# A band of probabilities formed on GpSimd and summed on ScalarE in the second top-p step

**Profiler page.** How to read it: one execution, slowest core, us unless ns; L and a number is a source line. 1 busy time by engine, 2 the same in 40 slices (tenths; PEclk the granted TensorE clock), 3 DMA queues, 4 the chain that set the end, 5 groups by cost and what they waited for, 6 DMA issues and landing times.

```text
span 924.2 us, 15368 instructions
## 1 busy us (share of the span) xinstructions
PE 726.4 (79%) x5089; PEld 531.9 (58%) x5091; DVE 677.6 (73%) x2322; ACT 474.3 (51%) x699; POOL 219.6 (24%) x477
## 2 busy tenths in 40 slices
PE   4999999689988438699999897778778697775284
PEld 2455554348877324577777576565446485675153
DVE  6758668704434276888994579999898999996768
ACT  4767677114434215355646375568687495602141
POOL 3302230524555523000000034042241332500000
PEclk9999999679999859899999999788789797897588
DMA  8663000165665320000000000000000003001001
GB/s 163 101 99 66 18 24 1 47 186 160 197 192 176 108 79 1 1 1 1 2 1 1 1 1 2 2 1 1 0 1 1 1 3 92 1 1 30 0 1 45
DMA packets 50436, 41.91 MB, mean 45 GB/s; under 512 B 7376, under 2 KB 48208, under 8 KB 50352
## 3 DMA queue, kind: packets, MB, share of 16 engines
q1 hardware_dynamic: 33136, 21.00, 8.1%
q0 software_dynamic: 11456, 14.62, 7.6%
q10 hardware_dynamic: 5760, 5.27, 2.1%
HBM read 39.69 MB, written 9.57 MB: 53 GB/s over the span
## 4 chain that ended last, share of the span: by engine, by line
DVE 36%; PE 18%; issue 5%; ACT 4%; DVEq 1%; SPq 0%; DMA 0%; POOLq 0%; POOL 0%; ACTq 0%
DVE big L1498 5%; PE bank L1928 4%; DVE cand L1412 3%; PE bank L2020 3%; PE bank L2003 3%; DVE rm L1267 3%; DVE cand L1273 3%; DVE hacc L1407 2%; DVE cand L1432 2%; DVE top L1427 2%; DVE big L1487 2%; DVE big L1484 1%; PE bank L1935 1%; PE bank L1985 1%; ACT big L1760 1%
## 5 line engine op out<-in xcount | busy, mean ns | idle before, releaser
L2003 PE MATMUL bank<-ident,big 128*128 128x128 f32 x512 | 81.4, 309 | 34.9 <-DVEq L1533 26.3
L1760 ACT ACTIVATE big<-bank 128x512 f32<-128x512 f32 x128 | 70.9, 597 | 72.2 <-PE bank L2003 71.9
L2003 PEld LDWEIGHTS bank<-ident,big 128*128 128x128 f32 x512 | 62.5, 156 | 61.9 <-DVEq L1533 27.5
L1935 PE MATMUL bank<-parts,adjT 128*128 128x128 bf16 x1536 | 91.4, 223 | 7.7 <-DVE parts L1259 4.3
L1935 PEld LDWEIGHTS bank<-parts,adjT 128*128 128x128 bf16 x1536 | 89.7, 100 | 10.5 <-issue 6.6
L1928 PE MATMUL bank<-kk,qq 64*128 64x512 f32 x256 | 76.1, 720 | 15.7 <-ACT big L1730 15.6
L1730 ACT ACTIVATE big<-bank,negm 128x2048 f32<-128x2048 f32 x32 | 62.6, 1958 | 49.0 <-DVE fsc L1537 40.6
L1498 DVE SCALAR_TENSOR_TENSOR big<-big,st 128x2048 f32<-128x2048 f32 x32 | 73.9, 2347 | 4.9 <-PE bank L2003 4.9
L365 POOL DMA_INDIRECT ys_scratch<-big,parts x62 | 59.9, 967 | 66.7 <-ACT big L720 51.5
L600 DVE TENSOR_TENSOR big<-big,bank 128x512 f32<-128x512 f32 x31 | 21.3, 687 | 62.4 <-ACT big L738 52.9
L794 PE MATMUL bank<-big,xn 128*128 128x512 f32 x128 | 62.2, 608 | 5.6 <-DVE big L512 5.6
(11 more groups left out here) (355 smaller groups left out, 1469.1 us busy)
## 6 DMA issues: line engine op xcount, KB each, us to landing
big<-in_L_ffn_w_dram SPq DMA_DIRECT2D x93, 128.0 KB
big<-in_adj_dram POOLq DMA_DIRECT2D x8, 512.0 KB, 7.6
big<-xs_scratch ACTq DMA_DIRECT2D x31, 132.0 KB
kk<-in_adj_dram POOLq DMA_DIRECT2D x4, 512.0 KB, 8.1
qq<-in_adj_dram POOLq DMA_DIRECT2D x4, 512.0 KB, 9.9
big<-ys_scratch SPq DMA_DIRECT2D x8, 256.0 KB, 4.7
xs_scratch<-hacc SPq DMA_DIRECT2D x9, 132.0 KB
xs_scratch<-hacc ACTq DMA_DIRECT2D x8, 132.0 KB
```

Source lines behind the costliest of these rows:

```text
L1760: nc.scalar.activation(MT[:, 4 * q:4 * q + 4, s * P:(s + 1) * P], bank[:, 5 + q % 2, :].rearrange("p (j i) -> p j i", j=4), ACT.Copy).then ...
L1935: mm = nc.tensor.matmul(bank[:, b, i * P:(i + 1) * P], adjT[:, jt, t * P:(t + 1) * P], parts[:, k, jt, :], start=(jt == 0 and k == 0), sto ...
L2003: mm = nc.tensor.transpose(bank[:, 5 + q % 2, j * P:(j + 1) * P], mk[:, s, jt * P:(jt + 1) * P], ident[:, :])
```

**Starting point.**

- median of 3 runs: 928.59 us (928.27 to 928.91)
- the profiled execution's own time: 926.07 us
- its span in the trace: 924.2 us
- VectorE busy: 677.6 us (73%)
- TensorE matmul busy: 726.4 us (79%)
- ScalarE busy: 474.3 us (51%)
- GpSimd busy: 219.6 us (24%)
- granted TensorE clock, mean: 0.895
- chain that ended last, by engine: VectorE 36%, TensorE 18%, issue 5%, ScalarE 4%
- a middle group of the second step, 695.3 to 731.2 us: VectorE 34.44 of 35.90 us busy, ScalarE 24.88, GpSimd 11.47

**Reference program.**

```python
def _top_p_attention(X, W1, W2, W3):
    q = X @ W1.T @ W2.T
    k = X @ W3.T
    probs = softmax(q @ k.T, axis=-1)
    idx = argsort(-probs); sp = take_along_axis(probs, idx)
    keep_sorted = cumsum(sp) - sp < 0.9
    A = probs * mask            # mask: keep_sorted put back in place
    return A / A.sum(-1)

for n in range(2):              # STEPS
    A = _top_p_attention(Xa, W1, W2, W3)
    Xf = R @ Xf
    Xa = A @ Xa
    Z = Z + Xf @ U1[n].T + Xa @ U2[n].T
```

**Patch.** In groups 1 to 7 of the second step the band of tile s = 1 is no longer formed on VectorE. GpSimd forms it in two operations over 2048 columns (`lower`), into the buffer of the probabilities of the previous group's second tile (`spare`). It starts once both thresholds of the group are found and VectorE has finished the previous group. VectorE takes the segment maxima from there. ScalarE adds the band up in one pass (`sum_of`). The `exp` of the next group's second tile writes that same buffer, so it now waits for the maxima (`band_read`) and the sum (`summed`). Some semaphores of the first stage are merged into one; that part of the diff is left out.

```diff
+        def spare(g):
+            return prob[:, (g + 1) % 2, 1, :]
...
+                def lower(g):
+
+                    p = prob[:, g % 2, 1, :]
+                    pool.wait_ge(found, 4 * g + 4)
+                    pool.wait_ge(m_ready, NG + g)
+                    nc.gpsimd.tensor_scalar(spare(g), p, bt[:, B_TB + g % 2, 1:2], None, ALU.is_le)
+                    pool.drain()
+                    nc.gpsimd.tensor_tensor(spare(g), spare(g), p, ALU.mult).then_inc(lowered, 1)
...
                     for s in range(G):
                         after_second(g, s)
+                    lower(g)
...
                         for s in range(G):
-                            dve.wait_ge(found, 4 * g + (s + 3 if g else 2 * s + 2))
+                            if g and s:
+                                dve.wait_ge(lowered, g)
+                                lowg = spare(g)
+                            else:
+                                dve.wait_ge(found, 4 * g + (s + 3 if g else 2 * s + 2))
+                                if s:
+                                    since(vc)
+                                v = op(nc.vector.scalar_tensor_tensor(
+                                    out=lowg, in0=prob[:, b, s, :], scalar=bt[:, B_TB + b, s:s + 1], in1=prob[:, b, s, :],
+                                    op0=ALU.is_le, op1=ALU.mult, accum_out=mass[:, b, s:s + 1]))
+                                since(v)
+                            for j in range(NSEG[n] - 1):
+                                vc = op(nc.vector.max(cg[:, s, 8 * j:8 * j + 8], lowg[:, j * SEG:(j + 1) * SEG]))
+                            j = NSEG[n] - 1
+                            w = nc.vector.max(cg[:, s, 8 * j:8 * j + 8], lowg[:, j * SEG:(j + 1) * SEG])
                             if s:
-                                since(vc)
-                            v = op(nc.vector.scalar_tensor_tensor(
-                                out=lowg, in0=prob[:, b, s, :], scalar=bt[:, B_TB + b, s:s + 1], in1=prob[:, b, s, :],
-                                op0=ALU.is_le, op1=ALU.mult, accum_out=S1(Q_, s)))
-                            since(v)
-                            for j in range(NSEG[n]):
-                                vc = op(nc.vector.max(cg[:, s, 8 * j:8 * j + 8], lowg[:, j * SEG:(j + 1) * SEG]))
+                                w.then_inc(band_read, 1)
+                            else:
+                                vc = op(w)
...
-                        op(nc.vector.scalar_tensor_tensor(out=S(FH), in0=Z[:, b, :], scalar=1.0 - TOP_P, in1=S(Q_),
-                                                          op0=ALU.mult, op1=ALU.subtract))
-                        fh = ch.n
+                        dve.wait_ge(band_read, g + 1)
...
+                    else:
+                        if g:
+                            dve.wait_ge(summed, g)
+                        fh = op(nc.vector.scalar_tensor_tensor(out=S(FH), in0=Z[:, b, :], scalar=1.0 - TOP_P,
+                                                               in1=mass[:, b, :], op0=ALU.mult, op1=ALU.subtract))
...
                     if gg >= 2:
                         act.wait_ge(f_ready, gg - 1)
+                    if n and g > 1 and s:
+                        act.wait_ge(band_read, g)
+                        act.wait_ge(summed, g - 1)
...
+                    if g > 1 and (s or k):
+                        act.wait_ge(summed, g - 1)
...
+                def sum_of(g):
+
+                    act.wait_ge(lowered, g)
+                    act.wait_ge(tried, tries(g + 1, 0, 0) + (2 if g + 1 < NG else 0))
+                    nc.scalar.activation(waste1, spare(g), ACT.Copy, accum_out=mass[:, g % 2, 1:2]).then_inc(summed, 1)
...
                     if g + 1 < NG:
                         below(g + 1, 0, 0)
+                    if g and g < NG:
+                        sum_of(g)
+                    if g + 1 < NG:
                         exp(1, g + 1, 1)
                         below(g + 1, 1, 0)
                         below(g + 1, 0, 1)
```

More of the change, by code:

```diff
@@ L178, in build @@
         adj_ld = [sem(f"adj_ld{k}") for k in range(NS)]
-        consts, identities = sem("consts"), sem("identities")
+        consts = sem("consts")
         ach_v, ach_a, ach_p = sem("ach_v"), sem("ach_a"), sem("ach_p")
@@ L255, in zero_tail @@
             zero_rows(eng, bass.ds(at_, SB)).then_inc(zeroed, 16)
-        (ld_g, b_iota, b_upper, ln_ready, xg_ready, xT_done, xT_out, gl_done, l21, e21, oh_ready, rank_done, pos_ready,
+        (ld_g, ln_ready, xg_ready, xT_done, xT_out, gl_done, l21, e21, oh_ready, rank_done, pos_ready,
          block_ready, at_ready, tail_ready, rsum_done, rsum_out, rsum_in) = (sem("b_" + v) for v in (
-             "ld_g", "iota", "upper", "ln_ready", "xg_ready", "xT_done", "xT_out", "gl_done", "l21", "e21", "oh_ready",
+             "ld_g", "ln_ready", "xg_ready", "xT_done", "xT_out", "gl_done", "l21", "e21", "oh_ready",
              "rank_done", "pos_ready", "block_ready", "at_ready", "tail_ready", "rsum_done", "rsum_out",
@@ L262, in build @@
         b_got = [sem(f"b_got{c}") for c in range(NC)]
-        zeros_ready, zeroed = sem("zeros_ready"), sem("zeroed")
+        zeroed = sem("zeroed")
         (t_done, t_out, h_done, sil_done, g_ready, d_done, y_out, b_x) = (sem("b_" + v) for v in (
@@ L328, in _ @@
                     nc.gpsimd.affine_select(out=m[:, :], in_=m[:, :], compare_op=ALU.not_equal, fill=1.0, base=0,
-                                            pattern=[[-1, P]], channel_multiplier=1).then_inc(identities, 1)
+                                            pattern=[[-1, P]], channel_multiplier=1).then_inc(consts, 1)
                 nc.gpsimd.memset(ones[:, :], 1.0).then_inc(consts, 1)
@@ L334, in _ @@
                     load(u)
[L335 to L339, removed]
+                nc.gpsimd.iota(iotai, pattern=[[1, MB]], base=0, channel_multiplier=0).then_inc(consts, 1)
+                nc.gpsimd.iota(toki, pattern=[[P, NT]], base=0, channel_multiplier=1).then_inc(consts, 1)
+                nc.gpsimd.iota(trashi, pattern=[[1, 2]], base=N, channel_multiplier=2).then_inc(consts, 1)
+                nc.gpsimd.memset(tail, 0.0).then_inc(consts, 1)
+                pool.wait_ge(consts, 4)
                 nc.gpsimd.affine_select(out=upper, in_=ones[:, :], compare_op=ALU.is_gt, fill=0.0, base=0,
-                                        pattern=[[1, P]], channel_multiplier=-1).then_inc(b_upper, 1)
-                nc.gpsimd.memset(cum[:, 0, :], 0.0).then_inc(b_upper, 1)
+                                        pattern=[[1, P]], channel_multiplier=-1).then_inc(consts, 1)
+                nc.gpsimd.memset(cum[:, 0, :], 0.0).then_inc(consts, 1)
                 pool.wait_ge(ld_bias, 16)
@@ L520, in _ @@
                         nc.vector.tensor_copy(wT, bank[:, 5, 0:D]).then_inc(wT_out, 1)
-                        dve.wait_ge(b_iota, 3)
-                        dve.wait_ge(zeros_ready, 1)
+                        dve.wait_ge(consts, 7)
+                        dve.wait_ge(consts, 8)
                         ch.mark(nc.vector.tensor_copy(tokf, toki))
@@ L529, in _ @@
                         dve.wait_ge(ld_g, 32)
-                        dve.wait_ge(b_upper, 2)
+                        dve.wait_ge(consts, 10)
                         dve.wait_ge(csum_done, 1)
@@ L836, in rank @@
                     if c == 0:
-                        pe.wait_ge(b_upper, 2)
+                        pe.wait_ge(consts, 10)
                     pe.wait_ge(oh_ready, c + 1)
@@ L847, in rank @@
                     mm.then_inc(rank_done, 1)
-                pe.wait_ge(identities, 2)
+                pe.wait_ge(consts, 2)
                 turn_wn(0)
@@ L863, in _ @@
                         pe.wait_ge(ld_g, 32)
-                        pe.wait_ge(consts, 2)
+                        pe.wait_ge(consts, 4)
                         nc.tensor.matmul(bank[:, 7, 0:E], ones[:, :], gatew, start=True, stop=True).then_inc(csum_done, 1)
@@ L1008, in build @@
         fl = sb("fl", [P, 2 * G])
+        mass = sb("mass", [P, 2, G])
         eq8 = sb("eq8", [P, 2, G, 8])
@@ L1031, in build @@
         (l_done, nm_ready, p_ready, m_ready, f_ready, flags_up, flags_sum, tq_done, mt_out, pv_done, rx_done, rx_added,
-         xa_out, ab_done, ab_rest, ab_part, ab_mid, ab_fin, w_done, sp_done, sp_part, tried, counted, c_ready, found, u_done, u_act,
+         xa_out, ab_done, ab_rest, ab_part, ab_mid, ab_fin, w_done, sp_done, sp_part, tried, counted, lowered, summed,
+         band_read, c_ready, found, u_done, u_act,
          u_dve, add_done) = names(
@@ L1036, in build @@
             "ab_fin", "w_done", "sp_done", "sp_part",
-            "tried", "counted", "c_ready", "found", "u_done", "u_act", "u_dve", "add_done")
+            "tried", "counted", "lowered", "summed", "band_read", "c_ready", "found", "u_done", "u_act", "u_dve", "add_done")
         KB = ((4, 5, 6, 7), (0, 1, 2, 3))
```

**Estimate beforehand.** VectorE was taken to set the pace where the change acts. Four middle groups by 1 us, two by 2.5 and the last by 3.5 gave +12.5, rounded down to +9: 937.5 us, range 924 to 952.

**Effect.** The kernel now needs 1.4% more time.

The changed kernel took 939.46 us (median of 8 runs) against 927.92 us of the kernel before: a ratio of 1.0139, 95% interval 1.011 to 1.0169. That is 11.5 us by the medians and 12.9 us by the ratio. The profiled execution took 938.95 us, its span is 937.2 us. The granted TensorE clock is as before (0.893 against 0.895).

A forecast was written before the change was run, and what follows sets the result against it.

The forecast's parts named there:

- VectorE sets the pace, and 16.4 us is the most there is to gain: Seven groups: VectorE, busy 34.44 of a group's 35.90 us, loses one 2.35 us pass each, at most 16.4 us.
- The band is not ready in time in a middle group: Middle group: GpSimd's second band takes about 12 us from the start of `lower`, so maxima start some 1 us later.
- break-even of 10.8: Group 4: from `lower`'s possible start at about 695.3 us to the old second band's end at 706.1, 10.8 us.
- The 2.35 us on top: Start of `lower`: VectorE's first band, starting with it, costs GpSimd up to 2.35 us more.
- Four middle groups lose 1 us each: Four middle groups: maxima start some 1 us later than before, so each group is 1 us longer.
- Groups 2 and 3 lose 2.5 us each through ScalarE: Groups 2 and 3: the chain of waits runs through ScalarE's copies, about 2.5 us lost in each.
- The last group loses 3.5 us: Group 7: no row maximum in between, so VectorE waits 3 to 4 us more, entered as 3.5.
- The sum: Whole kernel: four middle groups by 1 us, two by 2.5, the last by 3.5, nothing elsewhere: +12.5 us.
- The rounding down for slack: Whole kernel: +12.5 us was lowered to +9 for slack on the way.
- The ring through ScalarE: From `lower` through ScalarE's pass, `exp`, trials and GpSimd's threshold to the next `lower`: 36 us, as long as the group.

**Why the prediction was right, and which of its steps were not.**

**The main cause.** The loss of 1.4% has two parts of about the same size. VectorE's first band of a group (a pass with two inputs in SBUF) and GpSimd's operations hold each other up, and ScalarE's added pass, with the waits of the `exp` for it, delays what follows. In groups 1, 3, 4 and 5 GpSimd's comparison was first: the first band took 4.89 to 5.68 us in place of 2.35, and these 2.6 to 3.3 us are more than the 2.35 us pass that was saved. In groups 2, 6 and 7 VectorE was first: one of the last small steps of the threshold was held behind its pass, GpSimd began the comparison 2.9 to 4.0 us after the group's start, and VectorE waited for the band, 16.9 us in all.

The first part is shown from three sides. With an unused GpSimd comparison added to the kernel before, the first band took 4.89 to 5.68 us in all seven groups and the kernel 1.0149 of its time (the change 1.0139). The same comparison started only behind the first band cost nothing (1.0002). The whole GpSimd part of the change started behind the first band gave 1.0195, since VectorE then waited 35.0 us in all for the band. For the second part: with the second band back on VectorE and only ScalarE's pass and its waits kept, the kernel took 1.0068 of the time before, about half of the loss, and one of GpSimd's last threshold steps came behind VectorE's first band in the same groups 2, 6 and 7, where before it did so in group 7 alone.

The Trainium skill states the contention in "SBUF — State Buffer", section "Who interferes with whom": a VectorE instruction with two SBUF inputs contends with a GpSimd instruction that reads SBUF, and which of them is held is decided by who issued first. By that rule both orders should show here, and both do: VectorE held for 3.3 us in group 4, GpSimd for 2.1 us in group 6. Of VectorE's two-port modes the section says that the other engine fully blocks for the whole instruction. Here the hold was shorter than that: VectorE's pass ended 0.4 us after the 5.48 us comparison, too early to have waited for its end. Whether the two meet in their reads or in their writes, no run here separates.

**VectorE sets the pace, and 16.4 us is the most there is to gain.** Half right. With the second band left out altogether, but ScalarE's sum of it kept, the kernel was 4.7 us faster than before (0.9939), and 10.7 us faster than the kernel with ScalarE's sum and the band on VectorE. In the trace groups 4 to 7 together gained 9.3 us, as much as their four passes. Groups 1 to 3 together gained nothing, since groups 2 and 3 end with a wait for TensorE that grew from 5.1 to 12.0 us. More than half of what the passes are worth pays for ScalarE's side.

**The band is not ready in time in a middle group: 12 us against a break-even of 10.8.** This step failed where it was worked out, in group 4. GpSimd needed 10.28 us there, from 699.09 to 709.37, and VectorE asked for the band at 710.50: it did not wait. The comparison, put at 3 to 5 us, took 5.48 us, the product, put at 6.5 us, took 4.65 us. The 2.35 us on top, which I laid on GpSimd, did not fall on it where GpSimd was first; there VectorE was held instead, for longer. That is where group 4's 1.00 us came from, 3.33 us of hold less 2.35 us saved, and that it equals the 1 us of the forecast is luck. (The 12 us also needed the low end of my 3 to 5 us.) The mechanism of the forecast, a late band and a waiting VectorE, held in groups 2, 6 and 7.

**Four middle groups lose 1 us each.** Groups 1, 4, 5 and 6 lost 0.19, 1.00, 0.27 and 2.65 us, 4.1 in sum. In group 6 the threshold itself came late: its last one-column step missed the start of VectorE's pass by 0.05 us, took 2.33 us, and VectorE then waited 4.71 us for the band.

**Groups 2 and 3 lose 2.5 us each through ScalarE.** Too much: 1.67 and -0.24 us. With the second band back on VectorE and only ScalarE's sum and later `exp` kept, group 2 still lost 1.74 us, and in the chain of that group stands ScalarE's pass of 2 us, which was not in it before. VectorE's 4.40 us wait for the band in group 2 added nothing to this, because the group ends with the wait for TensorE. That kernel lost about 6 us in all; I had given groups 2 and 3 these 5 us, and where the part of it that lies outside the seven groups is spent stays open.

**The last group loses 3.5 us.** Too little: 5.32 us. It has no row maximum to fill the time, and GpSimd, one of whose last threshold steps took 2.04 us behind VectorE's first band (and two earlier ones 2.2 us each behind its masking passes), began the comparison only 4.0 us after the group's start. VectorE waited 7.77 us in place of its 2.35 us pass.

**The sum.** +12.5 by its terms, rounded down to +9; measured 11.5 us by the medians, 10.86 us in the seven groups of the traces. The rounding down for slack had no row behind it. The terms missed in both directions, 3.6 us too much in groups 2 and 3, 1.8 too little in the last, and in the middle groups the sum fits although the hold on VectorE was not in it. So the forecast of slower was earned in part, by the late band and ScalarE's side; that the total of 937.5 us came so near 939.46 is luck. The ring through ScalarE, put at 36 us, was rightly seen as being as long as the group: it left the thresholds of groups 2, 6 and 7 late.

**What to carry to other kernels.**

Before moving an elementwise pass from VectorE to GpSimd, look at what VectorE does in the window in which GpSimd would work: beside maxima or a row maximum from PSUM a wide comparison was free (1.0002), beside a two-input pass, in seven groups, it cost 1.5% of the kernel. A GpSimd part has to fit into the time that VectorE spends on other operations, not into the time until the result is wanted. And before building the offload, find out what is left to gain by leaving the pass out while everything that the offload adds elsewhere stays: here, with ScalarE's extra 2 us pass, it was 4.7 us and not 16.4. That pass and its waits alone cost about 6 us.

**What the runs showed of the hardware that I had not expected.**

- A comparison with one input over 128x2048 in float32 took 5.48 us on GpSimd, longer than the product of two inputs (4.65 us, or 4.53 us in some groups); the product of a tile with itself took 3.60 us. In "GPSIMD Engine Reference", section "Engine selection", the Trainium skill puts one-input elementwise operations on GpSimd at roughly line rate; the 2.7 ns for each column measured here, against 1.15 ns in VectorE's band pass, do not bear that out.
- VectorE's held pass ended 0.4 us after the end of GpSimd's comparison, whether it had been issued 0.20 us behind its start (5.68 us long) or 0.99 us (4.89 us long). Issued 3.22 us behind it, in the last group of the kernel before with the unused comparison started behind the first band, it took 2.66 us. All three fit a hold that ends about 3.5 us into the 5.48 us. So the recorded length of the GpSimd comparison overstates how long it holds VectorE. With the product of the tile with itself the hold ended 3.4 us after its start, near its recorded end (3.60 us).
- GpSimd's operations of one column, 0.19 us each, became 2.1 to 2.3 us when issued behind such a VectorE pass, so a chain of tiny threshold steps can be put back by a whole wide pass. A wide GpSimd operation is held in the same way: the product of the tile with itself, issued 0.19 us behind VectorE's first band, took 5.60 us in place of 3.60.
